# Two-layer graph network with attention over three hops: queries scaled instead of states in hop 2, hop 1's product from summed states, hop 0's head sums computed during hop 2 into the queries' place

## What was changed

In hop 1 the product by the query is made once per unit, from the four running sums in SBUF, where it was made once per slot from the scaled state in PSUM. In hop 2 ScalarE scales the queries (64 columns) and no longer the states (512 columns), and VectorE multiplies the gathered states in SBUF by them, once per unit. The head sums of hop 0 are computed during hop 2, eight units behind it, and are written over the unit's queries, from where the output stage loads them; this stage sums only hops 0 and 2 along the slots, since hop 1's head sums come from states already summed. Finished rows are put in the queries' place as well, instead of into a ring of 12.

```diff
@@ -19,6 +19,7 @@
 HEADS, HD = 8, 8
 MW = HEADS * HD * HD
 HOPS = 3
+HOP_OF = (0, 2, 1)
 EPS = 1e-5
 NO_ROW = 1 << 20
 PAD = float(1 << 20)
@@ -47,7 +48,7 @@
 RT = 6
 RX = 5
 R1 = 4
-NR = 12
+GLAG = 8
 R1E = 6
 RG = 16
 LAST = CU - 1
@@ -281,10 +282,12 @@
 
         s_hops = ExitStack()
         gh, gm = ring("g", [P, 2 * EH, D], 2, s_hops), ring("g_first", [P, EH, D], 2, s_hops)
+        qw = ring("weighted_queries", [P, EH, D], 2, s_hops)
         crow, xrow = sb("carry_rows", [P, MW], F32, s_hops), sb("first_state", [P, MW], F32, s_hops)
         mg = ring("state", [P, EH, MW], 4, s_hops)
         pr = ring("product", [P, 2 * EH, MW], 2, s_hops)
-        rowf = ring("rows", [P, EH, D], NR, s_hops)
+        kve, kq = ring("kv_again", [P, EH, 2 * D], 3, s_hops), sb("kq", [P, EH, D], F32, s_hops)
+        scf = sb("scores", [P, EH * HEADS], F32, s_hops)
         s_hops.close()
         s_dense.close()
 
...
@@ -420,6 +422,11 @@
                 wait(sync, kv_z, u - 2)
                 sync.dma_start(efz[u % 3][:, :, :], by_slot(edge_attr)[:, u * EH:(u + 1) * EH, :]).then_inc(ef_in[u % 3], 16)
 
+            def load_kv(u):
+
+                wait(sync, g0_set, u - 2)
+                sync.dma_start(kve[u % 3][:, :, :], by_slot(d_kv)[:, u * EH:(u + 1) * EH, :]).then_inc(ef_in[u % 3], 16)
+
             def load_th(u):
 
                 wait(sync, turned_z, u - 2)
@@ -430,14 +437,14 @@
                 c = slice(u * EH, (u + 1) * EH)
                 wait(sync, scaled_f, u - RB + 1)
                 wait(sync, chained, EH * (u - RB + 1) + 1)
-                sync.dma_start(gg[u % RB][:, 1, :, :], by_slot(d_g[1])[:, c, :]).then_inc(back_in[u % RB], 16)
-                wait(sync, g0_set, u - RB + 1)
-                sync.dma_start(kvf[u % RB][:, :, :], by_slot(d_kv)[:, c, :]).then_inc(back_in[u % RB], 16)
+                sync.dma_start(gg[u % RB][:, 2, :, :], by_slot(d_g[1])[:, c, :]).then_inc(back_in[u % RB], 16)
+                sync.wait_ge(g0_set, u + 1)
+                sync.dma_start(gg[u % RB][:, 0, :, :], Q[:, c, :]).then_inc(back_in[u % RB], 16)
                 wait(sync, turned_f, u - RB + 1)
                 sync.dma_start(thf[u % RB][:, :, :], by_slot(d_tab)[:, c, 0:D]).then_inc(back_in[u % RB], 16)
                 m = u // 2
                 sync.wait_ge(g_kept[m % 2], 16 * len(range(m % 2, GROUPS, 2)) + landed(m, m % 2, 2))
-                sync.dma_start(gg[u % RB][:, 2, :, :], by_slot(d_g[2])[:, c, :]).then_inc(back_in[u % RB], 16)
+                sync.dma_start(gg[u % RB][:, 1, :, :], by_slot(d_g[2])[:, c, :]).then_inc(back_in[u % RB], 16)
                 wait(sync, added, u - RB + 1)
                 sync.dma_start(xf[u % RB][:, :, :], by_slot(d_x1)[:, c, :]).then_inc(back_in[u % RB], 16)
                 if u == 0:
@@ -539,6 +546,9 @@
                         sync.wait_ge(g_done, i + 1)
                         sync.dma_start(by_slot(d_g[hop])[:, 2 * EH * m:2 * EH * m + k, :],
                                        gh[m % 2][:, 0:k, :]).then_inc(g_kept[m % 2], 16)
+                u = g + 2 - E0 - GLAG
+                if 0 <= u < CU:
+                    load_kv(u)
                 f = F_STEP.get(g)
                 if f == -3:
                     for b in range(2):
@@ -602,7 +612,10 @@
                 for u in range(CU):
                     if hop == 1 and u < 4:
                         pool.wait_ge(mg_zero, u + 1)
-                    wait(pool, weighted, (hop - 1) * T + EH * (u - 4 + 1))
+                    if hop == 1:
+                        wait(pool, weighted, EH * (u - 4 + 1))
+                    elif u >= 4:
+                        pool.wait_ge(multiplied, CU + u - 4 + 1)
                     for k in range(EH):
                         t = u * EH + k
                         pool.indirect_dma_start(
@@ -623,7 +636,7 @@
                     t = u * EH + k
                     pool.indirect_dma_start(
                         out=out, out_offset=bass.IndirectOffsetOnAxis(ap=dst_out[:, t:t + 1], axis=0),
-                        in_=rowf[u % NR][:, k, :], in_offset=None,
+                        in_=Q[:, t, :], in_offset=None,
                         bounds_check=top, oob_is_err=False).then_inc(row_put[u % 3], 16)
             pool.wait_ge(x_steps, 9)
             pool.indirect_dma_start(out=out, out_offset=bass.IndirectOffsetOnAxis(ap=dst_x[:, 0:1], axis=0),
...
@@ -784,19 +797,25 @@
 
                 for hop, start in ((1, D0), (2, E0)):
                     u = g - start
-                    if 0 <= u < CU:
-                        pw = pwd if hop == 1 else pwx
-                        if hop == 2 and u == 0:
-                            act.wait_ge(g_done, GROUPS)
+                    if hop == 1 and 0 <= u < CU:
                         for k in range(EH):
                             t = u * EH + k
                             act.wait_ge(tile_in[t % RG], state_no(hop, t))
-                            wait(act, multiplied, (hop - 1) * T + t - len(pw) + 1)
-                            act.activation(pw[t % len(pw)][:, :], mg[u % 4][:, k, :], ACT.Copy,
+                            wait(act, acc_h, t - len(pwd) + 1)
+                            act.activation(pwd[t % len(pwd)][:, :], mg[u % 4][:, k, :], ACT.Copy,
                                            scale=wn12[:, t:t + 1]).then_inc(weighted, 1)
                     if hop == 1 and u == CU:
                         act.wait_ge(carried, 2)
                         act.activation(crow[:, :], bank[7][:, :], ACT.Copy).then_inc(crow_set, 1)
+                    if hop == 2 and 0 <= u + 1 < CU:
+                        v = u + 1
+                        if v >= 2:
+                            act.wait_ge(multiplied, CU + v - 2 + 1)
+                        for k in range(EH):
+                            t = v * EH + k
+                            ins = act.activation(qw[v % 2][:, k, :], Q[:, t, :], ACT.Copy,
+                                                 scale=wn12[:, t:t + 1])
+                        ins.then_inc(weighted, 1)
                     m = COPY_AT.get(u)
                     if m is not None:
                         i, k = (hop - 1) * GROUPS + m, group_of(m)
...
@@ -825,14 +844,13 @@
                     wait(act, summed_x, u - 1)
                     for k in range(EH):
                         t = u * EH + k
-                        ins = act.activation(gm[u % 2][:, k, :], gg[u % RB][:, HOPS - 1, k, :], ACT.Copy,
+                        ins = act.activation(gm[u % 2][:, k, :], gg[u % RB][:, 1, k, :], ACT.Copy,
                                              scale=at_x[:, t:t + 1])
                     ins.then_inc(masked, 1)
                 u = f - 3
                 if 0 <= u < CU:
                     act.wait_ge(added, u + 1)
-                    wait(act, row_put[u % 3], landed(u - NR, u % 3, 3, 16 * EH))
-                    act.activation(flat(rowf[u % NR][:, :, :]), pso[u % 2][:, 0:W], ACT.Copy).then_inc(rows_set, 1)
+                    act.activation(flat(Q[:, u * EH:(u + 1) * EH, :]), pso[u % 2][:, 0:W], ACT.Copy).then_inc(rows_set, 1)
                 if f == 41:
                     act.wait_ge(base_mm, 1)
                     act.activation(xbase[:, :], pxo[:, 0:D], ACT.Copy).then_inc(base_set, 1)
...
@@ -1042,10 +1060,10 @@
                     m = group_ready(u) if 0 <= u < CU else None
                     if m is not None:
                         i, k = (hop - 1) * GROUPS + m, group_of(m)
-                        ten.wait_ge(multiplied, (hop - 1) * T + 2 * EH * m + k)
+                        ten.wait_ge(multiplied, (hop - 1) * CU + min(2 * m + 2, CU))
                         wait(ten, g_done, i - 1 if hop == 1 or m else i)
                         if hop == 2 and m == 0:
-                            ten.wait_ge(multiplied, T)
+                            ten.wait_ge(acc_h, T)
                         for r in range(HD // 2 if hop == 1 and m == GROUPS - 2 else HD):
                             head_sum(hop, m, r)
                 f = F_STEP.get(g)
...
@@ -1231,11 +1249,13 @@
                 vec.scalar_tensor_tensor(accz[u % 3][:, k, :], before, same[:, t:t + 1], prz[k][:, :],
                                          ALU.mult, ALU.add).then_inc(acc_z, 1)
 
-            def by_query(hop, t):
-
-                u, pw = t // EH, pwd if hop == 1 else pwx
-                vec.tensor_tensor(ihj(pr[u // 2 % 2][:, u % 2 * EH + t % EH, :]), ihj(pw[t % len(pw)][:, :]),
-                                  over_j(Q[:, t, :]), ALU.mult).then_inc(multiplied, 1)
+            def by_query(u, states, queries):
+
+                out = pr[u // 2 % 2][:, u % 2 * EH:(u % 2 + 1) * EH, :]
+                vec.tensor_tensor(out.rearrange("p k (h i j) -> p (k h) i j", h=HEADS, i=HD),
+                                  states.rearrange("p k (h i j) -> p (k h) i j", h=HEADS, i=HD),
+                                  queries.rearrange("p (c i) -> p c i", i=HD).unsqueeze(3).to_broadcast(
```

(68 more changed lines are left out.)

## The program it belongs to

```python
norm = deg_inv[row] * deg_inv[col] * edge_weight
Q = relu(x @ Wq + bq).reshape(n, HEADS, D)
K = (x @ Wk + bk).reshape(n, HEADS, D)
V = (x @ Wv + bv).reshape(n, HEADS, D)
hidden = V * hopwise[0]
for hop in range(3):
    if hop == 0:
        Kj = relu(K[row] + ef)
        msg = norm[:, None, None, None] * einsum('ehi,ehj->ehij', Kj, V[row])
        M = segment_sum(msg, col, num_segments=n)
    else:
        M = segment_sum(norm[:, None, None, None] * M[row], col, num_segments=n)
    H = einsum('nhi,nhij->nhj', Q, M)
    nrm = sqrt(sum((H / sqrt(8)) ** 2, axis=-1))
    H = H / maximum(1, nrm)[..., None]
    hidden = hidden + hopwise[hop + 1] * H
x = x + hidden.reshape(n, 64)
```

## Baseline

| what | before |
|---|---|
| median of 3 runs | 1667.66 us |
| profiled execution, its own time | 1666.23 us |
| span in the profile | 1664.4 us |
| PE (TensorE matmul) busy | 1282.9 us, 77% |
| DVE (VectorE) busy | 1411.9 us, 85% |
| ACT (ScalarE) busy | 1091.3 us, 66% |
| POOL (GpSimd) busy | 1191.9 us, 72% |

### Profiler output for the unedited kernel

How to read it: one execution, slowest core, us unless ns; L and a number is a source line. 1 busy time by engine, 2 the same in 40 slices (tenths; PEclk the granted TensorE clock), 3 DMA queues, 4 the chain that set the end, 5 groups by cost and what they waited for, 6 DMA issues and landing times. The chain is left out here.

```text
span 1664.4 us, 22235 instructions
## 1 busy us (share of the span) xinstructions
PE 1282.9 (77%) x5842; PEld 797.2 (48%) x5842; DVE 1411.9 (85%) x2657; ACT 1091.3 (66%) x2992; POOL 1191.9 (72%) x1185
## 2 busy tenths in 40 slices
PE   4888888889888477778827777785778889888673
PEld 3666666566666344455513233332333335555452
DVE  6888988899998479999989999994656678999994
ACT  4998998699999555555535555545777766555552
POOL 7777777777775177777637777766766776777776
PEclk8999999899999789988868999987999899888997
DMA  4455554476666379999957888884433465666660
GB/s 135 101 129 116 128 128 123 119 173 163 161 152 147 95 221 333 324 334 320 331 192 281 317 301 309 305 304 114 114 114 108 116 181 160 177 178 176 173 173 16
DMA packets 282083, 313.84 MB, mean 189 GB/s; under 512 B 169105, under 2 KB 198665, under 8 KB 269670
## 3 DMA queue, kind: packets, MB, share of 16 engines
q1 hardware_dynamic: 225030, 246.39, 48.0%
q0 software_dynamic: 56928, 66.04, 15.7%
HBM read 214.54 MB, written 161.32 MB: 226 GB/s over the span
## 5 line engine op out<-in xcount | busy, mean ns | idle before, releaser
L608 POOL DMA_INDIRECT state<-state_hop,slot_of_src x392 | 392.0, 1000 | 135.4 <-issue 112.6
L870 PE MATMUL bank<-product,ident 128*128 128x512 f32 (+1 forms) x800 | 383.8, 638 | 128.0 <-DVE product L1237 127.8
L795 ACT ACTIVATE bank<-state,norm 128x512 f32<-128x512 f32 x392 | 254.6, 681 | 163.8 <-DMA state<-state_hop,slot_of_src 131.0
L1237 DVE TENSOR_TENSOR product<-bank,queries 128x512 f32<-128x512 f32 x392 | 263.0, 691 | 104.5 <-ACT bank L795 99.7
L870 PEld LDWEIGHTS bank<-product,ident 128*128 128x128 f32 x800 | 161.2, 206 | 344.1 <-issue 186.5
L584 POOL DMA_INDIRECT row_of_src<-node_rows,pos_int x196 | 195.3, 996 | 103.6 <-issue 58.2
L570 POOL DMA_INDIRECT x_edges<-in_x,dst_tiles x196 | 205.9, 1051 | 59.9 <-issue 58.8
L570 POOL DMA_INDIRECT x_edges<-in_x,src_tiles x196 | 199.9, 1020 | 62.6 <-issue 56.7
L624 POOL DMA_INDIRECT out<-rows,dst_out x196 | 192.4, 982 | 67.8 <-issue 53.3
L1443 DVE SCALAR_TENSOR_TENSOR acc<-acc,same_as_before,bank 128x512 f32<-128x512 f32 x196 | 146.5, 748 | 10.9 <-ACT bank L795 10.3
L1231 DVE SCALAR_TENSOR_TENSOR acc<-acc,same_as_before,bank 128x512 f32<-128x512 f32 x196 | 148.0, 755 | 0.0
(11 more groups left out here) (224 smaller groups left out, 2858.3 us busy)
## 6 DMA issues: line engine op xcount, KB each, us to landing
state_hop<-acc SPq DMA_DIRECT2D x96, 1024.0 KB, 4.7
x_nodes<-in_x SPq DMA_DIRECT2D x49, 256.0 KB, 4.6
src_row<-in_src_row SPq DMA_DIRECT2D x49, 256.0 KB, 3.6
out<-out_rows SPq DMA_DIRECT2D x49, 256.0 KB
dst_row<-in_dst_row SPq DMA_DIRECT2D x49, 256.0 KB, 3.5
kv_rows<-kv SPq DMA_DIRECT2D x49, 256.0 KB
gg<-head_sums SPq DMA_DIRECT2D x98, 128.0 KB
kv_back<-kv_rows SPq DMA_DIRECT2D x49, 256.0 KB
```

What stands on the lines that cost most here:

```text
L608: pool.indirect_dma_start(out=mg[u % 4][:, k, :], out_offset=None, in_=d_m[hop - 1], in_offset=bass.IndirectOffsetOnAxis(ap=sidx[:, t:t + ...
L795: act.activation(pw[t % len(pw)][:, :], mg[u % 4][:, k, :], ACT.Copy, scale=wn12[:, t:t + 1]).then_inc(weighted, 1)
L870: ins = ten.matmul(ph[:, 0:k * D].rearrange("p (c j) -> p c j", j=HD), ident[:, :], part, start=(r == 0), stop=(r == HD - 1))
L1237: vec.tensor_tensor(ihj(pr[u // 2 % 2][:, u % 2 * EH + t % EH, :]), ihj(pw[t % len(pw)][:, :]), over_j(Q[:, t, :]), ALU.mult).then_inc(mul ...
```

## Measured

Slower: a run takes 8.0% more time than it did.

The kernel after takes 1800.08 us, the median of 4 runs (1798.01 to 1807.35), against 1667.52 us before (4 runs, 1662.43 to 1668.52). The ratio is 1.0797, with a 95% interval of 1.0767 to 1.0827: 133 us slower, far outside the forecast range of 1660 to 1683 us. The profiled execution has a span of 1799.7 us.

What follows compares the result with a forecast made beforehand. The prediction took GpSimd's chain of gathers and scatters to bound the kernel. Hop 1 adds 14 us, hop 2 gives back 6 and the output stage 2: 6 us slower, 1674 us, range 1660 to 1683 us.

Steps and rivals of the forecast that it cites:

- GpSimd sets the end, so only what delays it costs time: From hop 1's first gather on, GpSimd's 392 gathers and then 196 scatters set the end; only their delays cost time.
- A gather keeps its 1.00 us and its pitch of 1.30: GpSimd's gathers: each about 1.00 us long, 0.30 us after the one before, so four per unit take 5.2 us.
- The sum: Whole kernel: hop 1's 14 us loss less 6 in hop 2 and 2 in the output stage, 6 us slower.
- Hop 1 becomes 14 us longer because VectorE falls behind: Hop 1: VectorE's unit takes 5.6 us against GpSimd's 5.2, so hop 2's gathers wait 14 us more.
- Hop 2 gives 6 of 9 us back: Hop 2: ScalarE no longer stands between gather and product, so 6 of 9 us of GpSimd's waits for its scaling go.
- The output stage gives 2 us back: Output stage: VectorE's step falls from 5.1 to about 4.1 us, taking 2 of 8 us off GpSimd's waits for finished rows.

## Looking back

### Why the prediction was wrong

**The main cause.** The change gives VectorE's product two inputs in SBUF, where one was in PSUM, and an instruction of 2.29 us instead of four of 0.69. An indirect DMA of GpSimd (a gather or a scatter) that starts while such an instruction runs is held: it ends 0.87 us after the instruction, where that is later than 1.00 us after its own start. The 392 gathers of hops 1 and 2 went from a mean of 1000 to 1347 ns, 136 us in all, and GpSimd's chain of gathers and scatters ends this kernel: 1800.1 us against 1667.5. With the product's queries moved to PSUM and nothing taken from its length, the gathers took 1007 ns and the kernel 1683.4 us, so the hold accounts for 117 of the 133 us. The other 16 are, to within 1 us, VectorE's new order in hop 1 (18.9 us), less what hop 2 gives back (6.7), and a longer output stage (4.8).

**GpSimd sets the end, so only what delays it costs time.** This held: the stage lengths, read from the starts of GpSimd's DMAs, account for nearly all of each difference. In the kernel with PSUM queries VectorE was what delayed it, at the end of hop 1: the last gather of that hop started at 1113.5 us, as before (1112.8), but the first of hop 2 at 1146.7 and not at 1127.7. ScalarE's saving (1091 to 1017 us busy) showed in the time only where it ended waits of GpSimd, in hop 2.

**A gather keeps its 1.00 us and its pitch of 1.30.** This is the step that failed. The sum took the pitch as a constant of the chain and asked only what GpSimd waits for between its instructions. Instead the gathers took 1347 ns on average, up to 3.10 us. The hold appears inside the instruction's duration, so no table of waits shows it. The trace of before had a gather of 1.40 us beside a product with two SBUF inputs, ending 0.87 us behind it. From that row the cost could have been estimated: a gather that starts half a pitch (0.65 us) into a product of 2.25 us is held for 2.25 + 0.87 - 0.65 - 1.00 = 1.5 us, and the change makes 98 such products, about 144 us. The measured excess is 136.

**Hop 1 becomes 14 us longer because VectorE falls behind.** Right in kind, a little short, and in the kernel as changed it is hidden under the hold: the hop took 66.0 us more, and VectorE idled for 68.6 us before its sums, where it had idled for 10.9. A sum behind the sum that it depends on has a pitch of 0.85 us, as forecast (four in 3.29 us), and the product takes 2.29 us against an estimated 2.25. With the product's queries in PSUM, VectorE went from its first sum to the start of its last in 274.1 us against 257.4 before, 16.7 more. The stage became 18.9 us longer; the rest is covered by one delay: the last sum's state, carried over to the next partition, went out 5.4 us after that sum, against 2.6 before, as TensorE was still at a group of head sums (1133.08 to 1139.31 us, with the last sum done at 1136.23). With hop 1 put back to its old order the stage took 270.7 us against 270.2.

**Hop 2 gives 6 of 9 us back.** Right in size once the queries lie in PSUM: 259.9 against 266.6 us, 6.7 less. All nine were gained, not six: no gather of hop 2 waited for ScalarE's scaling any more. About 2.5 us went again to gathers held by other VectorE instructions with two SBUF inputs, the new head sums of hop 0 and the output stage's (the hop's gathers took 198.9 us in all, against 196.5). In the kernel as changed the gain is buried under the hold, 329.5 us.

**The output stage gives 2 us back.** Wrong in sign: it became 4.6 us longer, and 4.8 in the kernel with the queries in PSUM. There the waits for finished rows did shrink, as forecast, from 10.8 us in 9 waits to 8.0 in 10:

```profile
POOL out L638 <- ACT queries L857: 8.0, 10, 5.2
```

VectorE's step of a unit got shorter too, 4.03 us for 5.10 (forecast 4.1). But the stage already had instructions with two SBUF inputs, the longest 0.95 us. Before, these ran in step with the scatters, four to a step, and held hardly any (982 ns per scatter). In a step of 4.03 us only three fit, and one of them is held by 0.20 us in nearly every step: 1022 ns per scatter, 8 us in all. With hop 1 also in its old order and the sum over three hops back, the step is 4.30 us, the hold 0.46, a scatter 1076 ns, and the stage 17 us longer than before. Work taken off VectorE, not on the path, lengthened the path.

**The sum without the hold of the gathers.** With the queries in PSUM the terms measure 18.9 - 6.7 + 4.8 = 17 us, and the kernel was slower by 1.0% (16 us); the forecast had 14 - 6 - 2 = 6. So even then the change does not pay: hop 1's order costs more than hop 2's gives. With hop 1 back in its old order the kernel still took 1679.6 us, 0.56% more than before, because of the output stage.

**What stays open.** That the gather is held at the reading of its row numbers from SBUF is an inference. The traces show that only its beginning can be held: a gather that began 0.12 us before a product (1001.01 against 1001.13) still took 1.00 us, as did those that began up to 0.029 us after one; of the five that began 0.030 to 0.039 us after one, four were held. No run took the row numbers from elsewhere. The account of the output stage is read from the traces: no run moved an operand of its product to PSUM. The kernels with the queries in PSUM in hop 2 alone and with four short products were run once each.

### What to carry to other kernels

Where GpSimd's indirect DMAs set the pace, look at each VectorE instruction with two SBUF tensors as an expense of GpSimd, and keep one operand in PSUM or the instruction short: one long product saved VectorE issue time and cost 136 us of gathers, four short ones cost 51, and one long product with its smaller operand (256 columns) in PSUM cost 3. Compare the longest instance of the pacing instruction with its median before pricing a change, and see what ran beside it. A stage whose two engines run in step may owe its speed to that, so shortening the engine off the path is not free.

### What the runs showed of the hardware that was not expected

- An indirect DMA of GpSimd, gather or scatter, that starts during a VectorE instruction with two SBUF inputs ends 0.87 us after it, unless its usual 1.00 us ends later still; the longest gather took 3.10 us against 1.00. The hold lasts one instruction: beside four in a row of 2.49 us in all a gather took 1.04 us.
- The hold can keep the two engines in step: a held scatter starts at the same point of VectorE's product step after step, and is longer by what three scatters (3.83 us) lack of the step, 0.20 us of 4.03 and 0.46 us of 4.30. A product that starts together with a scatter takes 0.99 us and not 0.95, so that meeting costs VectorE 0.04 us and the scatter nothing.
- The page "SBUF — State Buffer" of the Trainium skill, section "Who interferes with whom", also says that a probe saw `tensor_tensor` not stall a DMA, and infers that descriptor generation needs the write interface. For these indirect DMAs the measurement differs, 1.00 to 3.10 us, and decides.
- Two dependent sums of 512 columns have a pitch of 0.85 us on VectorE, against 0.66 from such a sum to an independent product behind it.
